# Attention and dense experts in one block of instructions instead of two with a barrier between

### Which function is being tuned?

```python
x = x + cross_attention(layernorm(x), ctx, mask)     # 16 x 112 x 256, 375 keys, 16 heads
x = x + dense_experts(layernorm(x))                  # stage changed here
x = x + slot_attention(layernorm(x), ctx)            # 3 rounds and a GRU
x = x + routed_experts(layernorm(x))                 # one of 8 experts per row

def dense_experts(x):
    gates = top2_softmax(cosine(x, centroids) + x @ w_route.T)     # 8 experts
    h = gelu(einsum('bsd,edh->bseh', x, w1) + b1)                  # 256 -> 128 for each expert
    return einsum('bse,bsed->bsd', gates, einsum('bseh,ehd->bsed', h, w2) + b2)
```

### What does the change do?

phase_2 is gone; its steps stand behind the attention pipeline in the same five instruction streams, without a barrier. The first expert product comes behind the last attention sums, and the drain of attention (projection, gates, bias of the last rows) and the weight fold are put between the steps at fixed step numbers. GpSimd splits the first group of x and the first half of w1 by itself; VectorE and ScalarE split the rest. The key rows of the first group are squared out of `cx0`, the slot stage's own buffer, and those of the other groups out of three row buffers. The roots of the key rows are made in three pieces per group, those of the slots in two. The last group's roots and statistics move into the slot stage.

```diff
-def norm_roots(pool, sig, wait, apart, mv, half, tmp, mean, roots, at):
...
-def phase_1(nc, ctx, a, t):
...
+def phase_1(nc, ctx, slots, a, t):
...
+    xs = [[sb(f"xnT_{part}0", [P, DC, GN], F32R) for part in ("hi", "lo")]]
+    w1s = [sb(f"w1_{part}", [P, DC, E0 * F0], F32R) for part in ("hi", "lo")]
+    w2s = [sb(f"w2_{part}", [P, E0, D], F32R) for part in ("hi", "lo")]
+    xs += [[sb(f"xnT_{part}{g}", [P, DC, GN], F32R) for part in ("hi", "lo")] for g in range(1, NG)]
...
+    fact = t["w1"][:, :, 0:D]
+    keyrows = sb("rows", [KP, 3, KT, D])
+    rsq, rms = t["rsq"], sb("rms", [KP, GB * KT])
+    half2 = sb("half2", [P, 1])
+    ph, py = pt, ps
...
+        def rows(b):
+            if b == GB + 2:
+                sp.wait_ge(squared, GB * KT)
+            if b >= GB + 3:
+                sp.wait_ge(squared, (b - 2) * KT)
+            sp.dma_start(keyrows[:, b % 3], a["ctx"][b].rearrange("(t p) d -> p t d", p=KP)).then_inc(rows_in[b % 3], 16)
+
+        sp.wait_ge(turned, 16 * B)
+        for i in range(GB):
+            context_rows(sp, a, i, t["cx0"], i, t["c_in0"])
+        sp.wait_ge(*pf_done("A1", B - 1))
+        for b in range(GB, B):
+            rows(b)
+        for i in range(GB):
+            context_columns(sp, a, i, t["cT0"], i, t["c_in0"])
 
 
...
+        def first(n):
+            if n >= STEPS:
+                return
+            g, e = n // E0, n % E0
+            pe.wait_ge(x_lo, g + 1)
+            if n >= 2:
+                pe.wait_ge(gelud, n - 1)
+            else:
+                pe.wait_ge(*copied(NQ - 1, 1))
+                pe.wait_ge(*copied(NQ - 1, 3))
+            if g == 0 and e % (E0 // 2) == 0:
+                pe.wait_ge(w1_lo[2 * e // E0], 1)
+            terms = [(c, *xy) for c in range(DC) for xy in passes]
+            for i, (c, x, y) in enumerate(terms):
+                m = pe.matmul(ph[:, n % 2, 0:GN], w1s[x][:, c, e * F0:(e + 1) * F0], xs[g][y][:, c, :],
+                              start=(i == 0), stop=(i == len(terms) - 1))
+            m.then_inc(hidden, 1)
+
+        def second(n):
+            if not 0 <= n < STEPS:
+                return
+            g, e = n // E0, n % E0
+            pe.wait_ge(hid_lo, n + 1)
+            if n >= 2:
+                pe.wait_ge(added, GB * (n - 1))
+            else:
+                pe.wait_ge(masked, 16 * B)
+            if g == 0 and e % (E0 // 2) == 0:
+                pe.wait_ge(w2_lo, 2 * e // E0 + 1)
+            for i in range(GB):
+                for k, (x, y) in enumerate(passes):
+                    m = pe.matmul(y_bank(n, i), hs[x][:, n % HIDS, i * S:(i + 1) * S], w2s[y][:, e, :],
+                                  start=(k == 0), stop=(k == len(passes) - 1))
+            m.then_inc(expert, 1)
...
+        def fold_inputs(c):
+            if c:
+                pe.wait_ge(foldup, 2 * c)
+            else:
+                pe.wait_ge(t["slot_w_in"].sem, 160)
+                pe.wait_ge(xb_up, B)
+            for lo in (0, 512):
+                for o in range(DC):
+                    m = pe.matmul(pf[:, lo // 512, 0:min(512, 3 * D - lo)], swv[:, o, c * P:(c + 1) * P],
+                                  wih[:, o, lo:min(lo + 512, 3 * D)], start=(o == 0), stop=(o == DC - 1))
+            m.then_inc(folded, 1)
+
+        def fold_keys():
+            pe.wait_ge(foldup, 2 * DC)
+            for c in range(DC):
+                for o in range(DC):
+                    m = pe.matmul(pf[:, 0, c * D:(c + 1) * D], swq[:, o, c * P:(c + 1) * P], swk[:, o, :],
+                                  start=(o == 0), stop=(o == DC - 1))
+            m.then_inc(folded, 1)
 
...
+        gated_bias(B - 3)
+        logits(B - 2)
+        attend(B - 1, 1)
+        first(0)
+        turn_sums(B - 1)
+        first(1)
+        project(B - 1)
+        for n in range(2, STEPS + LAG):
+            second(n - LAG)
+            first(n)
+            if n == 3:
+                turn_gates(B - 2)
+            if n == 6:
+                turn_x2(B - 1)
+                gated_bias(B - 2)
+            if n == 8:
+                logits(B - 1)
+            if n == 10:
+                turn_gates(B - 1)
+            if n == 12:
+                gated_bias(B - 1)
+            if n == 14:
+                fold_inputs(0)
+            if n == 18:
+                fold_inputs(1)
+            if n == 22:
+                fold_keys()
...
+        def gelu(n):
+            act.wait_ge(hidden, n + 1)
+            if n >= 2:
+                act.wait_ge(hid_lo, n - 1)
+            act.activation(hid[:, n % 2, :], ph[:, n % 2, 0:GN], ACT.Gelu, bias=b1[:, n % E0:n % E0 + 1]).then_inc(gelud, 1)
...
+            if b < GB:
+                row, into = t["cx0"][:, b, kt, 0:D], keyrows[:, SPARE, 0, :]
+            else:
+                row = into = keyrows[:, b % 3, kt, :]
+            act.activation(into, row, ACT.Square, accum_out=rsq[:, g % 2, j:j + 1]).then_inc(squared, 1)
...
+        act.wait_ge(w2_in, 48)
+        second_hi(EXPERT_HALVES[0])
+        gate_exp(B - 2)
+        first_hi(EXPERT_HALVES[1])
+        for n in range(STEPS):
+            g, e = n // E0, n % E0
+            gelu(n)
+            hidden_hi(n)
+            if n == 1:
+                second_hi(EXPERT_HALVES[1])
+            if n == 5:
+                x2_up(B - 1)
+            if n == 8:
+                gate_exp(B - 1)
+            if n == 20:
+                act.activation(wh[0][:], whh[:], ACT.Copy).then_inc(w_hi, 1)
+            if e == E0 - 4 and g < NG - 1:
+                group_hi(g + 1)
+            for k in (2 * n - 8, 2 * n - 7):
+                if 0 <= k < B * KT:
+                    square(k)
 
 
...
+        def inputs_folded(c):
+            hi, lo = wg
+            dve.wait_ge(folded, c + 1)
+            for h, at in enumerate((slice(0, 512), slice(512, 3 * D))):
+                m = dve.tensor_scalar(hi[:, c, at], pf[:, h, 0:at.stop - at.start], in_w[:, c:c + 1], None, ALU.mult)
+            m.then_inc(foldup, 1)
+            dve.wait_ge(foldup, 2 * c + 1)
+            for h, at in enumerate((slice(0, 512), slice(512, 3 * D))):
+                m = dve.scalar_tensor_tensor(out=lo[:, c, at], in0=pf[:, h, 0:at.stop - at.start], scalar=in_w[:, c:c + 1],
+                                             in1=hi[:, c, at].bitcast(F32), op0=ALU.mult, op1=ALU.subtract)
+            m.then_inc(foldup, 1)
...
+        gates(B - 2)
+        second_lo(0, EXPERT_HALVES[0])
+        add_x(B - 1)
+        first_lo(EXPERT_HALVES[1])
+        for n in range(STEPS):
+            g, e = n // E0, n % E0
+            for i in range(GB):
+                add(n, i)
+            if n == 0:
+                second_lo(1, EXPERT_HALVES[1])
+            if n == 1:
+                gates_up(B - 2)
+            if n == 4:
+                add_bias(B - 2)
+            if n == 6:
+                choose(B - 1)
+            if n == 7:
+                gates(B - 1)
+            if n == 9:
+                gates_up(B - 1)
+            if n == 11:
+                add_bias(B - 1)
+            if n == 13:
+                inputs_folded(0)
+            if n == 17:
+                inputs_folded(1)
+            if n == 19:
+                key_factors()
+            if n == 21:
+                keys_folded()
+            if e == E0 - 1 and g < NG - 1:
+                group_stats(g)
 
 
     @block.gpsimd
@@ -931,6 +1200,64 @@
             pool.tensor_scalar(cn[:, 1:2], cn[:, 0:1], NORM_EPS ** 2, None, ALU.max).then_inc(su_p, 1)
...
+        def row_roots(g, part):
+            at = slice(g * GB * KT, (g + 1) * GB * KT)
+            if part == 0:
+                pool.wait_ge(squared, GB * KT * (g + 1))
+                pool.tensor_scalar(rms[:], rsq[:, g % 2, :], 1.0 / D, RMS_EPS, ALU.mult, ALU.add).then_inc(rowed, 1)
+                pool.wait_ge(rowed, 5 * g + 1)
+            third = slice(part * GB, (part + 1) * GB)
+            pool.tensor_tensor(t["row_root"][:, at.start + part * GB:at.start + (part + 1) * GB], rms[:, third],
+                               half2[:KP, 0:1].to_broadcast([KP, GB]), ALU.pow).then_inc(rowed, 1)
+            if part == KT - 1:
+                pool.wait_ge(rowed, 5 * g + 4)
+                pool.tensor_tensor(t["row_rms"][:, at], rms[:], t["row_root"][:, at], ALU.mult).then_inc(rowed, 1)
...
+        def first_parts():
+
+            es = EXPERT_HALVES[0]
+            cols = slice(es.start * F0, es.stop * F0)
+            pool.wait_ge(w2_in, 48)
+            pool.wait_ge(*pf_done("V1", B - 1))
+            pool.wait_ge(xnT2_up, GB)
+            pool.tensor_copy(xs[0][0][:], xnT_all[:, :, 0:GN]).then_inc(early_hi, 1)
+            pool.tensor_copy(w1s[0][:, :, cols], w1[:, :, cols]).then_inc(early_hi, 1)
+            group_lo(0)
+            pool.wait_ge(early_hi, 2)
+            pool.tensor_tensor(w1s[1][:, :, cols], w1[:, :, cols], w1s[0][:, :, cols].bitcast(F32), ALU.subtract).then_inc(w1_lo[0], 1)
...
+        norms(B - 2)
+        first_parts()
+        spread(B - 1)
```

(202 more changed lines are left out.)

342 lines of the change are left out of this document (74 added, 268 removed).

### What does the profiler show before the change?

The page is one execution under the profiler, slowest core; times in us unless marked ns, Lnnn a source line. Parts: engine busy times, 40 slices in busy tenths (PEclk is TensorE's granted clock), DMA queues, the critical chain, the costliest instruction groups (busy, mean ns, idle before and its releaser), DMA issues. The chain is left out here.

```text
span 1033.5 us, 23154 instructions
## 1 busy us (share of the span) xinstructions
PE 935.1 (90%) x7535; PEld 787.5 (76%) x7535; DVE 723.9 (70%) x2184; ACT 517.1 (50%) x1496; POOL 468.7 (45%) x654
## 2 busy tenths in 40 slices
PE   1999999999999779995899999999999993499997
PEld 1888888888888559893789899989989982256664
DVE  2789999999998576664577666777666665645453
ACT  1788888888888365762344433334443322111211
POOL 6576776777674275773021122213212222344532
PEclk9999999999999689996999999999999995699999
DMA  9201001000100042222600004300000006411110
GB/s 267 92 19 36 18 19 36 19 19 19 36 2 3 1 122 96 71 72 85 198 1 2 1 1 120 111 10 19 19 1 1 1 1 240 153 34 40 39 36 8
DMA packets 41059, 53.42 MB, mean 52 GB/s; under 512 B 6047, under 2 KB 37008, under 8 KB 40946
## 3 DMA queue, kind: packets, MB, share of 16 engines
q1 hardware_dynamic: 38930, 47.35, 14.8%
q0 software_dynamic: 2016, 4.64, 1.7%
HBM read 48.28 MB, written 4.62 MB: 51 GB/s over the span
## 5 line engine op out<-in xcount | busy, mean ns | idle before, releaser
L508 ACT ACTIVATE cx<-cT,nmax 112x375 f32<-112x375 f32 x256 | 153.3, 601 | 10.8 <-DVE nmax L635 8.2
L627 DVE CUSTOM_DVE_ANT_0 cT<-ps,maskf 112x375 f32<-112x375 f32 x256 | 128.0, 541 | 10.4 <-PE ps L309 9.6
L322 PE MATMUL pt<-ident,cx 112*125 112x112 f32 x768 | 122.9, 284 | 3.3 <-DVE eT L643 1.5
L1924 POOL TENSOR_TENSOR tr<-hT,wihT 128x448 f32<-128x448 f32 x24 | 28.0, 1165 | 211.4 <-ACT wihT L1631 211.4
L322 PEld LDWEIGHTS pt<-ident,cx 112*125 112x125 f32 x768 | 101.0, 188 | 26.4 <-issue 17.7
L1604 ACT ACTIVATE e<-pc,nb,kr 125x112 f32<-125x112 f32 x144 | 62.1, 442 | 54.0 <-DVE nb L1712 54.0
L2093 PE MATMUL e_ph<-e_up,e_xT 128*128 x168 | 80.6, 604 | 1.7 <-DVE e_xT L2316 1.7
L1150 DVE SCALAR_TENSOR_TENSOR x_ext<-py,gates,x_ext 112x256 f32<-112x256 f32 (+1 forms) x128 | 52.8, 477 | 26.4 <-PE py L1068 25.2
L1474 PEld LDWEIGHTS pc<-qT,cT 128*125 128x125 f32 x576 | 68.2, 189 | 3.3 <-ACT e L1604 1.2
L1485 PE MATMUL pu<-cx,e 125*112 125x257 f32 x288 | 70.4, 381 | 0.0
L1474 PE MATMUL pc<-qT,cT 128*125 128x112 f32 x576 | 68.5, 272 | 1.3 <-ACT e L1604 1.0
(11 more groups left out here) (331 smaller groups left out, 2702.3 us busy)
## 6 DMA issues: line engine op xcount, KB each, us to landing
e_up<-in_up_dram SPq DMA_DIRECT2D x8, 1024.0 KB, 14.5
ctxT<-in_ctxT_dram SPq DMA_DIRECT2D x16, 375.0 KB, 3.1
rows<-in_ctx_dram SPq DMA_DIRECT2D x16, 375.0 KB
cx<-in_ctx_dram SPq DMA_DIRECT2D x48, 125.0 KB
cT<-in_ctxT_dram SPq DMA_DIRECT2D x16, 375.0 KB
down<-in_down_dram SPq DMA_DIRECT2D x8, 512.0 KB, 7.0
down<-in_w_dram SPq DMA_DIRECT2D x2, 1024.0 KB, 11.9
x_rows<-x_ext SPq DMA_DIRECT2D x4, 455.0 KB, 3.6
```

What stands on the lines that cost most here:

```text
L322: m = pe.transpose(pt[:KP, j % 2, kt * S:(kt + 1) * S], ex[:, i % RING, kt * KP:(kt + 1) * KP], ident[:S, :S])
L508: act.activation(ex[:, i % RING, :], sm[:, i % RING, :], ACT.Exp, bias=nmax[par][:, i % H:i % H + 1], accum_out=esum[par][:, h:h + 1]).the ...
L627: dve.tensor_tensor_reduce(sm[:, i % RING, :], ps[:S, j, 0:KEYS], maskf[par][:], 1.0, -3.4028234e38, ALU.mult, ALU.max, mx[par][:, i % H:i ...
```

### How long did it take before?

| | us |
|---|---|
| median of 3 runs | 1035.14 (1034.84 to 1035.3) |
| the profiled execution | 1035.39, its span 1033.5 |

### What was expected?

TensorE was taken as the bound while experts run, the one-after-the-other order of stages around them. Gains of 13 (22 less 9), 2, 5.5 and 1 us, about 21, gave 1014 us, range 1005 to 1024.

### Did it help?

New time over old: 0.9929, so faster.

The changed kernel takes 1027.76 us (1025.79 to 1028.54, four runs) against 1034.99 us for the kernel before (1034.32 to 1035.3, four runs): a ratio of 0.9929, interval 0.9916 to 0.9941, or 7.2 us less. The profiled execution took 1027.4 us, its span is 1025.5 against 1033.5. The forecast was 1014 us, between 1005 and 1024.

A forecast was written before the change was run, and what follows sets the result against it.

The forecast's parts named there:

- first expert product earlier: At the end of attention: expert products start near 351 us instead of 373.61, some 22 us earlier.
- work moved between the steps (drain, fold): In the expert steps: the weight fold at 4 us and the attention tail at 5 lengthen the stream.
- stalls between the steps: In the expert steps: 11 us of stalls lie in the 95 us stage, with 2 us net gain.
- gap before the slot stage: After the last expert product: about 3.5 us of the 9.11 us gap stay, a gain of 5.5 us.
- the slot stage and what follows: At the slot stage's start: perhaps 1 us back from a clock that falls for less long.
- The step that failed: In the expert steps: cut roots and earlier weight split ease 11 us of stalls, fold's VectorE work competes; 2 us net gain.
- The 84 us for 32 steps: In the expert steps: one steady step takes 2.63 us, so 84 us for 32, against the stage's 95.
- One reason that the prediction gave for fewer stalls: In the expert steps: the weight split done earlier eases stalls from long VectorE and GpSimd bursts; part of 2 us net.
- The table loads: In the gelu stream: the gate's exponential adds 2 us of table loads, part of the slower side ending at 1038 us.
- The fold: Weight fold on TensorE, moved between expert steps: 4 us at full clock, half of its 8.5.
- VectorE's part of the fold: In the expert steps: 1.14 us a pair, about 16 us in all, competes with additions that free the output banks.
- The strongest other side: Hidden values' chain and VectorE bursts stall all 32 steps by 0.7 us, 22 in all; 1038 us; slower overall 0.03.

### Why the prediction had the direction and a third of the size

**The cause of the gain.** The drain of the attention stage is a chain of waits in which TensorE has little to do (5.61 us busy of the 10 from 350 us on, in the kernel before), and the change lets expert steps run in it: the first expert product comes 25.0 us earlier (348.63 for 373.61 us). With the drain put before the first step again, and nothing else undone, the kernel took 1036.57 us, 1.0026 of the kernel before: the whole gain of 7.2 us goes. So the other parts of the change, the missing barrier among them and the loss told below too, come to nothing when added up in that kernel's trace: the first product is 9.7 us earlier than before, the gap ahead of the slot stage 5.9 shorter, the steps 13.6 longer (first to last product) and the rest 2.4 longer.

**The cause of the loss.** The prediction counted about 21 us of gain, the trace has 8.0. Term by term, in the trace of the changed kernel:

| term | forecast | measured |
|---|---|---|
| first expert product earlier | -22 | -25.0 |
| work moved between the steps (drain, fold) | +9 | +9.7 |
| stalls between the steps | -2 | +10.1 |
| gap before the slot stage | -5.5 | -5.9 |
| the slot stage and what follows | -1 | +3.0 |
| sum | -21.5 | -8.0 |

Moved work is the room the pieces take in TensorE's timeline: 6.3 us for the fold and 3.4 for the drain. Stalls are what is left of the steps, first to last product, beyond 32 times 2.63 us and the moved work: 95.0 less 84.2 is 10.8 us before, 114.7 less 84.2 less 9.7 is 20.9 after. About half of the increase, 5.0 us, is time in which TensorE stands idle (11.9 us in eight places, 6.9 in five before); the rest is steps at a low clock and 0.1 us in each undisturbed step.

**The step that failed** is the one that read 11 us of stalls in the expert steps before and took 2 us off them "net", because the roots were cut into pieces and the weights split earlier. The stalls grew by 10.1 us. The step looked at VectorE's work in the fold and did not lay the moved GpSimd and ScalarE instructions beside the steps they were put into. The low part of `wh`, a weight matrix of the slot stage, was VectorE's in the kernel before (2.71 us). It is now GpSimd's, 3.53 us at step 21, with 2.09 us for x and 1.7 for roots behind it. The hidden values' own chain (gelu 0.64, high part 0.58, low part 1.12 to 1.16, 2.4 us with no waits counted) already fills the 2.6 us of one step that lie between a hidden value's two products, so whatever stands ahead of a low part goes to TensorE: 5.08 us of idle time, and 2.0 more because the granted clock fell behind it. With this one instruction moved to the end of GpSimd's stream, where the engine was idle, the kernel took 1019.57 us, 0.9864 of the kernel before against 0.9929. That is the largest part of the missing gain, 6.0 us of the stalls' 10.1.

**Why the chain has no slack** is seen in the loops of the two kernels. In each turn of its loop the kernel before makes the first product of a step and then the second product of two steps ago; the changed kernel makes the second one first. So two steps' products stood between a hidden value's two products, and now one step's do. The low part of a hidden value and the product that reads it, before and then after:

```profile
449.02 1.16 POOL L1205 TENSOR_TENSOR hid_lo<-hid,hid_hi 128x448 fp32r<-128x448 f32 x1 [1.48 <-ACT hid_hi L1113]
...
452.76 0.28 PE L1068 MATMUL py<-w_hi,hid_hi 128*112 128x256 f32 x1
```

```profile
446.64 1.16 POOL L1215 TENSOR_TENSOR hid_lo<-hid,hid_hi 128x448 fp32r<-128x448 f32 x1 [1.66 <-ACT hid_hi L698]
447.86 0.37 PE L516 MATMUL ps<-w_hi,hid_hi 128*112 128x256 f32 x1
```

Before, the low part was ready 2.58 us ahead of its product, and 2.7 us of roots right behind it on GpSimd (0.20, 2.27 and 0.21) cost TensorE nothing. Afterwards it is ready 0.06 us ahead. The 84 us for 32 steps were taken from steps of the old order at 2.63 us; at 2.73 they are up to 3 us more (an estimate, 0.1 times 32). No run puts the old order back, so how much of the other stalls it would take away is not shown.

One reason that the prediction gave for fewer stalls did hold: the wait of 3.52 us for VectorE's additions, which stood behind its work for the fold and for `wh`, is gone.

```profile
387.91 0.34 PE L1068 MATMUL py<-w_hi,hid_hi 128*112 128x256 f32 x1 [3.52 <-DVE x_ext L1150]
```

**The table loads** were in the prediction as a risk of 2 us, on the slower side only. They were certain from the diff, since an exponential stood between two gelus: two loads of 1.28 us, 1.9 us of idle time and, in the changed kernel's trace, 1.6 us of low clock behind it. With the gate's function changed so that no table is loaded (the last row's gates then have other values), 1.5 us went in one pair of kernels (109.6 for 111.1 us of steps) and 3.0 in the other, while the times of this edit alone (0.9913, 0.9885 to 0.9941) can't be told from 0.9929. The Trainium skill, on the page "ScalarE: Activation LUTs", under "What ACT_TABLE_LOAD costs", has 1283 ns for a load and 1380 ns for a drain with each. The trace agrees with the load; no drain of that length is there, the exponential starts 1.30 us after the load does.

With the low part of `wh` made last and no table loaded the kernel took 1018.86 us, 0.9844, and by the same count 12.4 us of stalls were left in the steps, near the 10.8 of the kernel before; up to 3 of them are the 0.1 us of each step.

**The fold** was put at 4 us at full clock, half of 8.5. It took 6.3. The 8 products of the second part took 1.89 us before as well as after: they had run at the full clock already, and only part of the first part was slowed (0.57 granted from 360 to 370 us, 1.00 from 370 to 380). An average clock was applied to a stretch that lay across its edge. Made twice, the fold cost 4.4 us more, so most of it is a true part of the bound and not hidden in a wait.

**VectorE's part of the fold** was put at 16 us that would compete with the additions. It is 8.1, and no wait of TensorE in the steps names VectorE. In the kernel before, VectorE's instructions of this work add up to 16.5 us. Of these 4.6 are the high and low part of `wh` (1.88 and 2.71), which the diff gives to ScalarE and GpSimd. Most of what is left of the difference is time in which VectorE itself was held up. The same two instructions, before and then after:

```profile
374.51 3.31 DVE L1176 TENSOR_SCALAR fact<-in_w_row,slot_w 128x256 f32<-128x256 f32 x2
...
379.55 1.12 DVE L1179 TENSOR_TENSOR brz<-bih,bhh 128x4 f32<-128x4 f32 x1
```

```profile
422.74 0.60 DVE L968 TENSOR_SCALAR down<-in_w_row,slot_w 128x256 f32<-128x256 f32 x2
423.26 0.15 DVE L969 TENSOR_TENSOR brz<-bih,bhh 128x4 f32<-128x4 f32 x1
```

Four columns took 1.12 us while GpSimd was working through its own SBUF operands without a pause, and 0.15 while it was idle. The Trainium skill, on the page "SBUF — State Buffer", under "SBUF: two separate sides", says why for an instruction with two SBUF inputs, as the second row is, beside a GpSimd one that reads SBUF: whichever starts first has the port pair that the two share for its whole length. The trace agrees, with 1.12 us against 0.15.

**The slot stage** was to get 1 us back and lost 3.0. Two new small buffers had moved its buffers by 96 and then 144 bytes. With padding that restores their old place modulo 64 bytes, in the kernel with the low part of `wh` last and no table load, the rest took 555.2 us, against 558.1 to 558.9 in the changed kernels without it and 555.8 before. The medians of the times, 1016.85 and 1018.86 us, go the same way within overlapping intervals.

**The strongest other side** of the prediction, a stall of 0.7 us in every step, did not come in this size: undisturbed steps take 2.73 us against 2.63, a seventh of it. It had the chain right, though, which it put at about its slack. The large losses are few and long, at the places where the diff put bursts.

### What carries over to other kernels?

When independent work is moved into a pipelined stream, lay every moved instruction beside the step it lands in, engine by engine, and compare the sum with the slack of the chain that runs through that engine, not with the engine's average load. Work that slack out from the order of the new loop: exchanging two products in it took away one whole step. One instruction of 3.5 us cost 6 us at step 21 and next to nothing after the last step (a gap of 3.31 us for 3.26). Take prices for moved work from stretches where the engine ran free and the clock is known; and when new small buffers shift large ones, compare a product's median time before and after.

### What did the runs show of the hardware that was not expected?

- Where a buffer starts matters to TensorE's fp32 products here: 128x448 products with `wh_lo` had a median of 367 ns with buffers off by 96 and 144 bytes, and 363 ns in the old place modulo 64. Which of the moved buffers does it was not tried.
- The same idle time of 1.90 us was followed by steps at a low clock in one execution (0.60 granted from 384 to 388 us, the step took 4.3 us instead of 2.7) and at full clock in two others (1.90 and 1.88 us). After 5.1 us of idle time the clock was low in all three traces that had it (the product after it took 0.55 us, in the changed kernel); after 3.31 us, in the kernel with the fold made twice, it was not.
